# Cross-attention and gated linear attention on 8 cores: v of position 0 projected earlier, positions 2 and 3 routed one by one

### What does this kernel compute?

```python
def xattn(x, ctx):                       # both quantised to fp8 and back with one scale each
    return einsum('bmk,bkn->bmn', fp8_qdq(layernorm(x)), fp8_qdq(ctx))

x = x + xattn(x, ctx) ; n = layernorm(x) # 4 positions x 512 rows x 512
# ffn over the 4 positions ("l"), 16 heads
y = silu(previous_position(n) * conv_w[:, 0] + n * conv_w[:, 1])
q, k, v, g = silu(y @ Wq), y @ Wk, y @ Wv, y @ Wg
q, k = rotary(q), rotary(k)
logits = einsum('bhld,hdr->bhlr', v, router_w)        # two routes
scores = softmax(logits); onehot = one_hot(argmax(scores))
norm = 1 / cumsum(onehot, axis=positions)             # how often this route was chosen so far
q_exp, k_exp = q * (scores * onehot) * norm, k * onehot
o = einsum('bhlm,bhmd->bhld', tril(q_exp @ k_exp.T * HDK ** -0.5), v)
out = x + (silu(g) * layernorm_per_head(o)) @ Wout
```

### What was edited?

TensorE projects v of position 0 before the second tile's products instead of behind them, and v of position 1 before that tile's transposes; g of position 0 comes right behind the transposes, and g of position 1 ahead of v of position 3. v of position 0 goes to another PSUM bank and waits for its weights piece by piece. The loop that repeats a matmul ahead of the ctx scale runs 74 times instead of 48. ScalarE takes the transposed own rows ahead of the ctx scale, copies one more piece of the v weights before it loads the silu table and the last three before `silu_y(1)`. VectorE rotates position 1 ahead of the second convolution. GpSimd chooses and counts positions 2 and 3 one at a time, position 3 behind the first `head_powers`; it also multiplies the matches of these positions by their weights (`claims`), which VectorE did before, and VectorE computes the weights of 2 and 3 separately. The last projection of tile 0 is no longer split around the transpose of position 2.

The diff, cut to its core:

```diff
-        ps_v = bank[3], bank[7], bank[3], bank[7]
+        ps_v = bank[2], bank[7], bank[3], bank[7]
...
 # ScalarE's list
+            take_own(0)
             act.wait_ge(s_sc, 1)
             ctx_z_round(0)
-            take_own(0)
             ctx_z_round(1)
             ctx_z_round(2)
             for u in range(4):
                 take_wv(u)
             ctx_z_round(3)
             take_own(1)
+            take_wv(4)
             nc.scalar.activation(silu_warm[:, :], mhalf[:, 0:1], ACT.Silu)
             silu_first()
             tap_here(0)
+            take_wv(5)
+            take_wv(6)
+            take_wv(7)
             silu_y(1)
-            for u in range(4, 8):
-                take_wv(u)
             take_qk(0)
             take_v(0)
             take_qk(1)
             tap_here(1)
+            take_v(1)
             silu_y(2, 0, 2)
             silu_y(2, 2, 4)
             silu_y(3)
-            take_v(1)
+            take_g(0)
             take_qk(2)
             take_v(2)
             square_o(0, 2)
+            take_qk(3)
+            take_g(1)
             take_v(3)
-            take_qk(3)
-            take_g(0)
-            take_g(1)
...
 # VectorE
-            def share_of(t):
-                dve.wait_ge(s_cnt, t + 1)
-                two = slice(2 * t, 2 * t + 2)
+            def share_of(first, n):
+                dve.wait_ge(s_cnt, max(first, 1))
+                those = slice(first, first + n)
...
             def pick(l):
-                dve.wait_ge(s_same, l // 2 + 1)
+                if l < 2:
+                    dve.wait_ge(s_same, 1)
+                    by = same
+                else:
+                    dve.wait_ge(s_claim, l - 1)
+                    by = claim
...
             def weigh(l):
                 n = l + 1
-                dve.wait_ge(s_weight, l // 2 + 1)
                 dve.wait_ge(s_pick, l + 1)
-                link(nc.vector.tensor_tensor(coef[:, l, 0:n, :], coef[:, l, 0:n, :],
-                                             weight[:, l, :].unsqueeze(1).broadcast_to([P, n, HEADS]), ALU.mult))
+                if l < 2:
+                    dve.wait_ge(s_weight, 1)
+                    link(nc.vector.tensor_tensor(coef[:, l, 0:n, :], coef[:, l, 0:n, :],
+                                                 weight[:, l, :].unsqueeze(1).broadcast_to([P, n, HEADS]), ALU.mult))
...
             normalise(1)
+            turn(1)
             convolve(1)
-            turn(1)
             dot(0, 2)
+            share_of(0, 2)
             pick(0)
             pick(1)
-            share_of(0)
             weigh(0)
             weigh(1)
             turn(2)
             dot(2, 1)
+            share_of(2, 1)
             head_squares(0, 2)
+            pick(2)
+            weigh(2)
             dot(3, 1)
-            pick(2)
-            pick(3)
-            share_of(1)
-            weigh(2)
             gate(0, 2)
             norm(0, 2)
+            share_of(3, 1)
             head_squares(2, 1)
             gate(2, 1)
+            pick(3)
             weigh(3)
...
 # GpSimd
+            def claims(l):
+                pool.wait_ge(s_weight, l)
+                nc.gpsimd.tensor_tensor(claim[:, l, 0:l + 1, :], same[:, l, 0:l + 1, :],
+                                        weight[:, l, :].unsqueeze(1).broadcast_to([P, l + 1, HEADS]), ALU.mult).then_inc(s_claim, 1)
...
-                if t:
-                    choices(0)
-            choices(1)
+            choices(0, 2)
+            count_first_two()
+            choices(2, 1)
+            count_third()
+            claims(2)
...
             head_powers(0, 2)
+            choices(3, 1)
+            count_fourth()
+            claims(3)
             head_powers(2, 1)
...
 # TensorE
-            keep_warm(48)
+            keep_warm(74)
...
             project_qk(0)
-            attend((2, 3), "z")
-            attend((2, 3), "a")
-            attend((2, 3), "c")
             project_v(0)
+            attend((2, 3), "zac")
             project_qk(1)
+            project_v(1)
             turn_x1(1)
-            project_v(1)
+            project_g(0)
             project_qk(2)
             project_v(2)
+            project_qk(3)
+            project_g(1)
             project_v(3)
-            project_qk(3)
-            project_g(0)
-            project_g(1)
             project_g(2)
             project_g(3, (0, 1, 2))
             turn_z(0)
             turn_z(1)
             project_g(3, (3,))
-            project_rows((0, 1, 2))
+            project_rows()
             turn_z(2)
-            project_rows((3,))
             turn_z(3)
```

More of the change, by code:

```diff
@@ L89, in xattn_ffn_kernel @@
         pairs = sb("pairs", [P, 2, 2, HEADS])
-        agree, same, coef = (sb(n, [P, L, L, HEADS]) for n in ("agree", "same", "coef"))
+        agree, same, claim, coef = (sb(n, [P, L, L, HEADS]) for n in ("agree", "same", "claim", "coef"))
         dots = sb("dots", [P, 10 * HEADS])
@@ L156, in xattn_ffn_kernel @@
         s_y = [sem(f"s_y{l}") for l in range(L)]
-        s_route, s_cnt, s_same, s_pick, s_weight, s_x1h = (sem(f"s_{n}") for n in ("route", "cnt", "same", "pick", "weight", "x1h"))
+        s_route, s_cnt, s_same, s_pick, s_weight, s_claim, s_x1h = (
+            sem(f"s_{n}") for n in ("route", "cnt", "same", "pick", "weight", "claim", "x1h"))
         s_QK, s_V, s_G = sem("s_QK"), sem("s_V"), sem("s_G")
@@ L531, in dot @@
                 link(nc.vector.tensor_reduce(to, dprod[:, 0:at].rearrange("p (g j) -> p g j", j=HDK), AX, ALU.add))
-            def share_of(t):
-                dve.wait_ge(s_cnt, t + 1)
-                two = slice(2 * t, 2 * t + 2)
-                link(nc.vector.reciprocal(share[:, two, :], cnt[:, two, :]))
-                dve.wait_ge(s_th, 2 * t + 2)
-                nc.vector.scalar_tensor_tensor(out=weight[:, two, :], in0=th[:, two, :], scalar=1.0, in1=share[:, two, :],
+            def share_of(first, n):
+                dve.wait_ge(s_cnt, max(first, 1))
+                those = slice(first, first + n)
+                link(nc.vector.reciprocal(share[:, those, :], cnt[:, those, :]))
+                dve.wait_ge(s_th, first + n)
+                nc.vector.scalar_tensor_tensor(out=weight[:, those, :], in0=th[:, those, :], scalar=1.0, in1=share[:, those, :],
                                                op0=ALU.add, op1=ALU.mult).then_inc(s_weight, 1)
@@ L543, in pick @@
                 n = l + 1
-                dve.wait_ge(s_same, l // 2 + 1)
+                if l < 2:
[4 more added lines that the diff above has]
+                    by = claim
                 nc.vector.scalar_tensor_tensor(out=coef[:, l, 0:n, :],
                                                in0=dots[:, DOT_AT[l] * HEADS:(DOT_AT[l] + n) * HEADS].rearrange("p (m h) -> p m h", m=n),
-                                               scalar=0.5 * HDK ** -0.5, in1=same[:, l, 0:n, :], op0=ALU.mult,
+                                               scalar=0.5 * HDK ** -0.5, in1=by[:, l, 0:n, :], op0=ALU.mult,
                                                op1=ALU.mult).then_inc(s_pick, 1)
@@ L698, in _, with choices @@
                                     route_dif[:, :, :].broadcast_to([P, K, BLOCK - P]), ALU.mult).then_inc(s_centred, 1)
[L699 to L704, removed]
+            def choices(first, n):
+                those, m = slice(first, first + n), first + n
+                pool.wait_ge(s_ve, first + n)
+                link(nc.gpsimd.tensor_scalar(wins[:, those, :].rearrange("p l (j h) -> p l j h", j=2),
+                                             v[:, those, :].rearrange("p l (j n) -> p l j n", j=2)[:, :, :, P:BLOCK],
                                              0.0, 0.5, ALU.is_ge, ALU.subtract))
-                for l in (2 * t, 2 * t + 1):
+                for l in range(first, first + n):
                     ins = nc.gpsimd.tensor_tensor(agree[:, l, 0:l + 1, :], wins[:, l, :].unsqueeze(1).broadcast_to([P, l + 1, HEADS]),
@@ L709, in choices, with count_first_two, count_third, count_fourth @@
                 link(ins)
-                n = 2 * t + 2
-                nc.gpsimd.tensor_scalar(same[:, two, 0:n, :], agree[:, two, 0:n, :], 2.0, 0.5, ALU.mult, ALU.add).then_inc(s_same, 1)
-                pool.wait_ge(s_same, t + 1)
-                if t:
[L714 to L717, removed]
+                nc.gpsimd.tensor_scalar(same[:, those, 0:m, :], agree[:, those, 0:m, :], 2.0, 0.5, ALU.mult, ALU.add).then_inc(s_same, 1)
+                pool.wait_ge(s_same, max(first, 1))
+            def count_first_two():
+                nc.gpsimd.tensor_tensor(cnt[:, 0:2, :], same[:, 0:2, 0, :], same[:, 0:2, 1, :], ALU.add).then_inc(s_cnt, 1)
+            def count_third():
+                link(nc.gpsimd.tensor_tensor(pairs[:, 0, 0, :], same[:, 2, 0, :], same[:, 2, 1, :], ALU.add))
+                nc.gpsimd.tensor_tensor(cnt[:, 2, :], pairs[:, 0, 0, :], same[:, 2, 2, :], ALU.add).then_inc(s_cnt, 1)
+            def count_fourth():
```

(25 more changed lines are left out.)

### What did one profiled run look like?

One profiled execution on the slowest core, in us unless ns is written; L12 is line 12 of the kernel. 1 busy time (PEld: TensorE's weight loads), 2 busy tenths in 40 slices (PEclk: granted clock), 3 DMA queues, 4 the chain that ended last, 5 costly groups with the idle time before them and its releaser, 6 DMA issues.

```text
span 88.1 us, 1303 instructions; the slowest of 8 cores (87.4 to 88.1 us)
## 1 busy us (share of the span) xinstructions
PE 55.3 (63%) x439; PEld 35.9 (41%) x439; DVE 67.0 (76%) x139; ACT 45.7 (52%) x110; POOL 26.2 (30%) x40
## 2 busy tenths in 40 slices
PE   0000000392000793399999695999999999999980
PEld 0000000120000792399849461565666666442640
DVE  1073953998999999589957899963999999987330
ACT  6023569696990039069999856026626213493100
POOL 0000054859329076900001100020230796390000
PEclk9999999999999999655899999999999999999999
DMA  2999999799999999799950000022000000000221
GB/s 37 322 145 318 301 283 322 229 248 355 422 346 293 247 361 235 209 377 376 309 175 4 0 0 0 7 57 62 0 0 0 7 0 0 0 0 0 109 70 60
DMA packets 3639, 13.84 MB, mean 157 GB/s; under 512 B 817, under 2 KB 1457, under 8 KB 2481
## 3 DMA queue, kind: packets, MB, share of 16 engines
q1 hardware_dynamic: 3634, 13.77, 50.8%
HBM read 12.98 MB, written 0.52 MB: 153 GB/s over the span
## 4 chain that ended last, share of the span: by engine, by line
PE 45%; DVE 24%; DMA 20%; SPq 4%; ACT 2%; issue 1%; POOL 1%; ACTq 0%
PE bank L819 22%; DMA craw<-in_ctx 20%; DVE cmax L384 10%; PE bank L869 4%; PE bank L785 4%; PE bank L883 4%; DVE xmax L378 4%; PE bank L801 3%; PE bank L751 3%; SPq L169 2%; PE bank L858 2%; DVE ctx_c L464 1%; DVE ctx_a L459 1%; PE bank L810 1%; ACT y L270 1%
## 5 line engine op out<-in xcount | busy, mean ns | idle before, releaser
L235 ACT ACTIVATE squares<-X,nmean 128x512 f32<-128x512 f32 x16 | 11.1, 714 | 7.1 <-DVE nmean L396 6.9
L739 PE MATMUL bank<-mask_row,ones 1*64 1x512 f32 x8 | 3.7, 1066 | 16.7 <-DMA mask_row<-in_mask 16.7
L378 DVE TENSOR_REDUCE xmax<-squares 128x2 f32<-128x1024 f32 x8 | 9.5, 1208 | 0.3 <-ACT squares L235 0.3
L384 DVE TENSOR_REDUCE cmax<-craw 128x1 f32<-128x1024 f32 x8 | 9.4, 1213 | 0.4 <-DMA craw<-in_ctx 0.4
L257 ACT ACTIVATE ctx_z<-craw,sc 128x2048 fp8e4<-128x2048 f32 x4 | 7.9, 2001 | 3.1 <-DVEq L456 3.1
L671 POOL TENSOR_TENSOR tree<-X 128x512 f32<-128x512 f32 x4 | 5.1, 1268 | 14.0 <-DMA X<-in_x 14.0
L391 DVE BATCH_NORM_STATS2 bst<-X 128x6 f32<-128x512 f32 x6 | 3.9, 685 | 5.6 <-DMA X<-in_x 5.6
L739 PEld LDWEIGHTS bank<-mask_row,ones 1*64 1x64 f32 x8 | 0.8, 213 | 17.9 <-issue 17.9
L819 PE MATMUL bank<-Wv,y 128*64 128x264 f32 x64 | 7.7, 388 | 0.0
L819 PE MATMUL bank<-Wqk,y 128*64 128x256 f32 x64 | 7.6, 380 | 0.1
L819 PE MATMUL bank<-Wg,y 128*64 128x256 f32 x64 | 7.3, 381 | 0.0
(11 more groups left out here) (125 smaller groups left out, 118.5 us busy)
## 6 DMA issues: line engine op xcount, KB each, us to landing
X<-in_x SPq DMA_DIRECT2D x3, 1024.0 KB, 13.0
craw<-in_ctx SPq DMA_DIRECT2D x4, 512.0 KB, 20.5
craw<-in_ctx SPq DMA_DIRECT2D x2, 1024.0 KB, 20.6
X<-in_x SPq DMA_DIRECT2D x2, 512.0 KB, 5.1
Wvt<-in_w_v_turned SPq DMA_DIRECT2D x1, 1024.0 KB, 22.0
Wqk<-in_w_qk SPq DMA_DIRECT2D x1, 1024.0 KB, 23.5
Wg<-in_w_g SPq DMA_DIRECT2D x1, 1024.0 KB, 22.6
Wo<-in_w_o SPq DMA_DIRECT2D x1, 1024.0 KB, 23.0
```

Source lines behind the costliest of these rows:

```text
L235: ins = nc.scalar.activation(squares[:, n % 3, i % PARTS, :], X[:, i, :], ACT.Square, bias=nmean[:, i:i + 1], accum_out=None if c in MOMEN ...
L378: nc.vector.tensor_reduce(xmax[:, c * PARTS:(c + 1) * PARTS], squares[:, n % 3, :, :], AX, ALU.max).then_inc(s_xmax, 1)
L384: return nc.vector.tensor_reduce(cmax[:, h:h + 1], craw[:, h // 2, h % 2 * width:(h % 2 + 1) * width], AX, ALU.max, apply_absolute_value=True)
L739: ins = nc.tensor.matmul(ps_mask[l // 2][rows(l % 2), :], ones[:, 0:TOK], mask_row[:, l, :], start=True, stop=True)
```

### How long did it take before?

| what | us |
|---|---|
| median of 3 runs (lowest to highest) | 89.89 (89.53 to 90.34) |
| the profiled execution's own time | 89.88 |
| its span (cores 87.4 to 88.1) | 88.1 |
| TensorE busy | 55.3 (63%) |
| VectorE busy | 67.0 (76%) |
| ScalarE busy | 45.7 (52%) |
| GpSimd busy | 26.2 (30%) |

### Did it help?

New time over old: 1.0189, so slower.

| | before | after |
|---|---|---|
| median (lowest to highest), us | 90.12 (89.53 to 90.35) | 92.5 (91.67 to 93.97) |
| ratio, 95% interval | | 1.0189 (1.0095 to 1.0283) |
| profiled execution, us | 89.88 | 91.67 |
| spans of its cores, us | 87.4 to 88.1 | 87.4 to 88.2, and one of 89.8 |

The change is slower by about 1.9%. In two of the four runs after, two cores of one die stand at a clock of 0.92 and take 91 to 92 us; the ratio leaves these runs out and rests on the other two, the median doesn't.

What follows compares the result with a forecast made beforehand. TensorE and VectorE nearly full until they meet, then VectorE's weighing of position 3, its norm and the last projection set the end. Heads' sums 0.3 us earlier, mostly eaten behind GpSimd: gain about 0.2, 89.7 us, between 88.8 and 90.5.

Steps and rivals of the forecast that it cites:

- TensorE's idle time: Before the second tile's products: v of position 0 fills the 1.02 us wait for ctx_a and a later 0.2.
- the clock should stay up: Near the ctx scale: 26 more repeats at 87 ns reach about 36.0, avoiding the earlier clock of 0.50.
- its gates end earlier: On TensorE: gates were to finish about 1.5 us earlier, while VectorE gains less.
- The way named for a slower end: Near the end: weighing 3 falls back behind the GpSimd chain by another microsecond, to 90.8 us; slower by over 1%: 0.16.
- The heads' sums of tile 0: On VectorE: to come about 0.3 us earlier, after earlier dot products, an earlier count and a third share.
- GpSimd's power: After the heads' sums of tile 0: takes 2.93 us, and only then come the choices of position 3.
- First choice to count: Position 3's choices on GpSimd, behind the power: about 1.6 us, from 1.87 for two positions; VectorE waits there.

### Why was the prediction wrong?

The forecast was 89.7 us, within 1%; the change came out 1.9% slower.

**Main cause: TensorE's clock in the last projection.** The change lets TensorE end its gates 1.1 us earlier (37.27 instead of 38.36 us from the ctx scale, on cores without a drop) and does the last projection of tile 0 in one piece, so it stands idle for 0.62 and 0.99 us ahead of the transposes of positions 2 and 3. On one core of eight in the profiled execution the granted clock then fell to 0.5 (1.2 GHz), and the last projection of the kernel, behind which only the final sums and the store come, took 5.36 us instead of 3.67. One such core sets the time. With idle matmuls in both pauses the same kernel took 89.52 us (ratio 1.0015, 0.9985 to 1.0045), and with only the projection of tile 0 split again 89.4 (0.9999); in ten runs of each no core took more than 87.9 us, where the core that lost its clock took 89.8. With the loop ahead of the ctx scale back at 48 and the first pause stretched to 3.21 us, all eight cores lost their clock (92.34, although work was left out). The Trainium skill, "TensorE: Matmul & The Clock Gate", Part 1, says that the half clock is the default and that activity releases the throttle; the trace agrees, with 0.57 in the window behind the two pauses on the core that fell and 1.00 where they were filled, but seven cores kept 1.00 with the same pauses.

**The step that failed.** The prediction took out TensorE's idle time, used the clock only at the ctx scale ("the clock should stay up") and then followed VectorE and GpSimd to the end. It never asked what TensorE does when its gates end earlier (1.5 us by the forecast, 1.1 measured) while the data of positions 2 and 3 come no earlier: the wait of 1.02 us for ctx_a went, and 0.62 and 0.99 us of idle time came, just ahead of the matmuls that end the kernel. The timeline before had the number that should have warned: there, the last block of tile 0's projection, 1.08 us, filled the wait for position 3's norm. Its leaving was in the diff and had no term in the sum. The way named for a slower end, position 3's weighing falling back behind GpSimd by another microsecond, was not the main one either: that weighing began 0.34 us later than before.

**Right: the early clock.** The longer loop of repeated matmuls, 74 instead of 48, was to reach to just before the ctx scale's matmul and keep the clock up. It did: 1.00 instead of 0.50 from 36 to 39 us. That loop alone, put into the kernel before, made it 0.4% faster (ratio 0.9958, 0.9932 to 0.9983). The forecast had left this gain out of its sum.

**Right in kind, short in size: VectorE and GpSimd.** The heads' sums of tile 0 were to come 0.3 us earlier and came 0.47 earlier (31.07 instead of 31.54 from the ctx scale on cores without a drop), and GpSimd's power and the choices of position 3 behind it were to eat all but 0.2 us of the gain. They ate more. The power took 3.51 us where 2.93 had been read, while the scaling ahead of it took 0.20 instead of 0.57: from the start of one to the end of the other 3.80 us instead of 3.59. First choice to count took 1.92 us where 1.6 was estimated, with 0.69 for one comparison over four positions. VectorE stood 1.02 us for the count. The last projection began 0.37 us later instead of 0.2 earlier: from the heads' sums to it the chain grew by 0.84 us where the forecast allowed 0.1. These two terms make up about 0.5 of that, and the rest was not taken apart.

**The sum as measured.** On a core without a drop the chain is 0.37 us longer; the loop takes back about as much (0.4% of 89.5 is 0.38), which is why the change without its pauses is level with the kernel before; the late drop adds the 1.7 us that remain, 48.70 against 47.01 from the scale.

**Open.** Why the power took 0.58 us longer was not tried. All eight cores have the two pauses, and what decides which of them lose the clock is not shown. With the loop back at 48 the changed kernel took 90.82 us (ratio 1.0166), but its one traced execution had no late drop: how often the drop comes there is not known. The changed kernel as it is was not run again beside the repaired ones.

### What carries over to other kernels?

When a change makes TensorE arrive earlier at data that come no earlier, look at the last matmuls: a pause just ahead of them can cost their clock, here 1.7 us on the core that was hit, while seven cores with the same pauses kept theirs. Keep a block of real work between the last waits, as the split projection did, or fill the wait with matmuls into an unused bank. On several cores look at each core's span and clock before the chain of waits: in the profiled execution seven of eight cores showed none of the loss.

### What did the runs show that was not expected?

- Two pauses of 0.62 and 0.99 us, with 0.44 us of transposes between them, were enough for a drop on one core of eight in the profiled execution, while one pause of 1.48 us with 1.8 us of work behind it brought none on any of eight.
- An early drop of the clock, between 36 and 43 us, cost nothing or 0.7 us: on three cores of the kernel before it left the end of the last projection at 46.6 to 46.7 us from the scale; on the core where it came earliest and lasted longest the end was at 47.35.
- GpSimd's power over 128x16 took 2.93 us on every core of the kernel before and 3.51 on every core of the changed one.
